# The projection's matmul behind the value products in a step of attention

## The diff under test

In each step the call that issues the projection's matmul moves from directly behind the scores to behind the value products. The condition on the last pair of heads is written with the step's number, since the loop over the value products sets `hp` anew.

```diff
                                          start=True, stop=True, tile_position=(64 * a, 0)
                                          ).then_inc(sc_mm, 1)
-                            if hp + 1 < HP:
-                                project(b, hp + 1, (i % 64) // 8, i % 8)
                         if i >= OUT_STEP:
...
                                                   start=(u % NT == 0),
                                                   stop=(u % NT == NT - 1))
                             mm.then_inc(pv_mm, 1)
+                        if i < UNITS - 64:
+                            project(b, i // 64 + 1, (i % 64) // 8, i % 8)
```

## The computation

```python
x = x + attn(layernorm(x))
x = x + ffn(layernorm(x))
# attn: q, k, v = split_heads(x @ Wq), split_heads(x @ Wk), split_heads(x @ Wv)
#       softmax(q @ k.T + position_bias) @ v, heads joined, @ Wo
# ffn:  bitlinear(gelu(bitlinear(x, w1)), w2)
```

## Baseline

| what | value |
|---|---|
| median of 3 runs | 2390.42 us (2388.68 to 2583.51) |
| span of the profiled execution, slowest core | 2395.0 us (cores 2369.5 to 2395.0) |
| TensorE matmul busy | 2267.8 us (95%) |
| ScalarE busy | 1526.5 us (64%) |
| VectorE busy | 1255.8 us (52%) |
| L952, exponential on ScalarE, x1024 | 1096.2 us, 1116 ns each |
| L782, scores, x2048 | 403.4 us, 389 ns each |
| L707, projection, x1024 | 384.3 us, 396 ns each |
| L812 and L818, value products, x1152 and x1280 | 327.7 and 348.4 us, 350 ns each |
| L1230, near multiplication on VectorE, x352 | 161.3 us, 460 ns each |
| mean granted TensorE clock, slowest core | 0.983 |

### Profiler output for the unedited kernel

How to read it: one execution, slowest core, us unless ns; L and a number is a source line. 1 busy time by engine, 2 the same in 40 slices (tenths; PEclk the granted TensorE clock), 3 DMA queues, 4 the chain that set the end, 5 groups by cost and what they waited for, 6 DMA issues and landing times.

```text
span 2395.0 us, 35811 instructions; the slowest of 8 cores (2369.5 to 2395.0 us)
## 1 busy us (share of the span) xinstructions
PE 2267.8 (95%) x10786; PEld 913.6 (38%) x10786; DVE 1255.8 (52%) x2489; ACT 1526.5 (64%) x1542; POOL 438.6 (18%) x600
## 2 busy tenths in 40 slices
PE   5998999999988999999999999999997999999997
PEld 2433333333323444444443333333332344444443
DVE  5356747777528778885323323323321775555431
ACT  4498899999974433333414999999997543333331
POOL 1002222222322111110110222222222211111000
PEclk9999999999989999999999999999999999999999
DMA  8256646655247566565650011110004664444432
GB/s 209 63 169 200 224 109 166 168 159 167 80 110 215 131 158 158 152 156 130 125 134 10 15 24 28 24 26 20 20 19 106 181 146 114 105 106 107 97 87 68
DMA packets 268247, 268.32 MB, mean 112 GB/s; under 512 B 196208, under 2 KB 217120, under 8 KB 267808
## 3 DMA queue, kind: packets, MB, share of 16 engines
q1 hardware_dynamic: 227360, 146.96, 24.8%
q0 software_dynamic: 39888, 117.61, 17.7%
q10 hardware_dynamic: 816, 1.47, 0.2%
HBM read 188.67 MB, written 47.69 MB: 99 GB/s over the span
## 4 chain that ended last, share of the span: by engine, by line
PE 80%; DMA 8%; DVE 3%; ACT 3%; issue 3%; POOL 1%; DVEq 1%; ACTq 0%; SPq 0%; POOLq 0%
PE PS L838 18%; PE PS L854 17%; PE PS L782 11%; PE PS L707 10%; PE PS L818 9%; PE PS L812 7%; PE PS L688 4%; PE PS L760 4%; ACT ew L952 3%; DMA rec_dram<-rec 2%; DMA den<-oTu 2%; DMA recB<-rec_dram 1%; DMA wv<-wv_in 1%; DVE oTu L1121 0%; DMA hm<-x_in 0%
## 5 line engine op out<-in xcount | busy, mean ns | idle before, releaser
L952 ACT ACTIVATE ew<-PS,shiftc 128x1024 bf16<-128x1024 f32 x1024 | 1096.2, 1116 | 89.8 <-PE PS L782 88.1
L962 ACT ACTIVATE h<-PS,zeroc,sxc 128x512 bf16<-128x512 f32 x256 | 197.4, 777 | 459.2 <-PE PS L854 459.0
L854 PE MATMUL PS<-w1q,xqT 128*128 128x512 fp8e4 x2048 | 452.3, 382 | 15.4 <-ACT h L962 15.4
L838 PE MATMUL PS<-w2q,hqT 128*128 128x512 fp8e4 x2048 | 446.6, 379 | 0.0
L782 PE MATMUL PS<-qT,kT 64*128 64x512 bf16 x2048 | 403.4, 389 | 32.1 <-ACT ew L952 28.9
L1230 DVE TENSOR_TENSOR ew<-ew,tab 128x436 bf16<-128x436 bf16 (+2 forms) x352 | 161.3, 460 | 443.9 <-ACT ew L952 443.3
L707 PE MATMUL PS<-ln1T,wqk 128*128 128x512 bf16 x1024 | 384.3, 396 | 8.4 <-ACT ln1T L891 8.4
L812 PE MATMUL PS<-ew,vd 128*65 128x512 bf16 (+3 forms) x1152 | 327.7, 350 | 27.8 <-DVE ew L1230 27.6
L818 PE MATMUL PS<-ew,vt 128*65 128x512 bf16 (+3 forms) x1280 | 348.4, 350 | 0.6 <-DVE oTu L1121 0.2
L854 PEld LDWEIGHTS PS<-w1q,xqT 128*128 128x128 bf16 x2048 | 201.2, 98 | 260.8 <-issue 23.1
L838 PEld LDWEIGHTS PS<-w2q,hqT 128*128 128x128 bf16 x2048 | 200.3, 98 | 241.7
(11 more groups left out here) (109 smaller groups left out, 1349.7 us busy)
## 6 DMA issues: line engine op xcount, KB each, us to landing
wch<-w1t_in SPq DMA_DIRECT2D x64, 512.0 KB, 4.5
wch<-w2t_in SPq DMA_DIRECT2D x64, 512.0 KB, 4.5
recB<-rec_dram POOLq DMA_DIRECT2D x64, 256.0 KB, 3.7
xo<-x_in POOLq DMA_DIRECT2D x32, 512.0 KB, 5.9
x_dram<-xo POOLq DMA_DIRECT2D x32, 512.0 KB, 3.2
xr<-x_dram POOLq DMA_DIRECT2D x64, 256.0 KB, 4.2
y_out<-xr POOLq DMA_DIRECT2D x64, 256.0 KB, 6.4
wqk<-wqk_in POOLq DMA_DIRECT2D x16, 512.0 KB, 6.9
```

The source lines that it names most:

```text
L838: mm = T.matmul(bank[4 + e], hqT[n % 2][:, j, :], w2q[:, j, 512 * e:512 * (e + 1)], start=(j == 0), stop=(j == 31))
L854: mm = T.matmul(bank[hg % 4], xqT[:, dc, 128 * t:128 * (t + 1)], w1q[:, hg, dc, :], start=(dc == 0), stop=(dc == 7))
L952: S.activation(out=ew[i % NEW].rearrange("p a c -> p (a c)"), in_=PS[:, 1024 * (i % 2):1024 * (i % 2 + 1)], func=AF.Exp, bias=shiftc, scal ...
L962: S.activation(out=h[n % 2][:, 512 * hg:512 * (hg + 1)], in_=bank[hg % 4], func=AF.Gelu, bias=zeroc, scale=sxc[:, n:n + 1]).then_inc(f1_ge ...
```

## A guess before measuring

The prediction took TensorE's 1.07 us attention step and ScalarE's exponential to limit the kernel in turns. The step stayed 0.32 + 0.52 + 0.23 = 1.07 us, lost shelter added 5 us: 2395 us, between 2380 and 2420 us.

## On the chip

The kernel now needs 0.78% more time.

The changed kernel takes 1.0078 times the time of the kernel before, 95% interval 1.0056 to 1.0099; its two undisturbed runs took 2408.51 and 2410.25 us against 2388.68 and 2390.42 us. Some runs of either kernel are lengthened by a lower TensorE clock on one die or both, and the ratio leaves these out. Timed again in a later experiment it took 1.0060 times as long, 1.0045 to 1.0074. So it is slower by 0.6 to 0.8%, some 14 to 19 us, clear of the noise.

What follows compares the result with a forecast made beforehand.

Steps and rivals of the forecast that it cites:

- What bounds the kernel: In attention, TensorE's step of about 1.07 us and ScalarE's exponential of 1,116 ns are about equal, taking turns as limit.
- A step that keeps its 1.07 us: TensorE's attention step: with the projection moved, 0.32 + 0.52 + 0.23 us again sum to 1.07 us.
- the first switch: From scores to a full-height product on TensorE: values start 0.32 us after the scores, as the projection does; same cost.
- The lost shelter: Values reach their wait for VectorE's near factors 0.23 us sooner and hold up the projection; estimated 5 us.
- The strongest way to a slower kernel: Near products of one batch, 176 of 352, each held up 0.23 us: 40 us; over 2% slower given 0.08.
- The forecast of no change that matters: Whole kernel: 2395 us, between 2380 and 2420 us; chance of staying within 2% 0.89.

## Afterwards

### Why the prediction was wrong

**Main cause.** The kernel became slower by 0.6 to 0.8%, and the larger part of it is that each step of attention with value products takes 13 ns more on TensorE. No running product hides the load of weights of the first full-height product after the score pair (two products side by side, each in one half of the array of 64 rows): in the records that load begins with its own product. Before the change this was the projection's, with 128 columns of weights; now it is a value product's, with 65, and such an open load of 65 columns takes longer than one of 128 (108 against 96 ns in the records). With the values' weights widened to 128 columns in the changed order, the step went back from 1089 to 1076 ns, attention from 1186.8 to 1176.5 us (both sequences, mean of the cores; 1174.5 before the change), and the time from 1.0060 or 1.0078 to 1.0027 times that of before. With the old order and a projection of only 65 columns the step was 1089 ns as well and the time 1.0034. A core has 896 steps with a projection, and 14 of 16 hold value products: 784 times 13 ns is about 10 us, as the widening gave back.

**What bounds the kernel: half right.** It was said that TensorE's step of 1.07 us and ScalarE's exponential are about equal, so that the two engines take turns as the limit. TensorE's half held: 13 ns more on it reached ScalarE in full, and 362 exponentials in 400 us became 358. But the 1,116 ns were the length of one exponential, and these overlap. With scores ready they start 1.00 us apart, so in most steps TensorE alone set the pace, some 7% slower than ScalarE could go.

**A step that keeps its 1.07 us: wrong, the failing step.** The forecast added the step up as 0.32 us from the scores to what follows, 0.52 for the values and 0.23 for the projection, in either order. It took the first switch, from the score pair to a full-height product, to cost the same whether the projection or the values follow, since both start 0.32 us after the scores. That distance is indeed about the same (319 and 316 ns). But a product's start in the records is not when its weights are in: the open load shows behind that start, in the distance to the next product, 227 ns behind a projection and 242 behind a value product. The sum moved the pieces about as if each kept its length; it measured 0.32 + 0.46 + 0.31 = 1.09 us. The row of the last pair of heads, where no projection goes ahead of the values, was taken as evidence and held the answer: its two value products, first behind the scores, span 0.62 us, against 0.59 us where the projection goes ahead of them.

The Trainium skill, page "TensorE: Matmul & The Clock Gate", section "Weight-path perf modes", states that the fast weight load needs the full 128 columns. The runs agree in that 128 columns load fastest: 96 ns, against 108 with 65 and 120 with 96. The same page, section "LDWEIGHTS (loading the stationary operand)", has a load's time rise with its columns, at columns/1.2 ns; an estimate by it is 54 ns for 65 columns and 107 for 128, so the changed order would be quicker. The runs show the opposite from 65 to 128 and agree only in the sign from 65 to 96; the measurement decides.

**The lost shelter, put at 5 us: about the right size, by another wait.** It was expected that value products waiting for VectorE's near factors would now hold up the projection, mostly while VectorE prepares the weights, in the first sequence. The wait for near factors did not grow: 23.2 us in the mean of the cores before and 22.5 after. What grew is the wait for VectorE's copies of the value sums. The step in which a new group of 16 units waits for them lasted 1567 ns in the first sequence before and 1673 to 1688 in all four runs with the changed order, but 1564 to 1585 in the three others with the old order; in the second sequence it was 1530 to 1570 in all of them. 28 such steps make about 3 us, in the half that was named. With wide weights, where the step is back at 1076 ns, the changed order still takes 1.0027 (1.0011 to 1.0043), about 6 us. These 3 us are part of it; where the others are stays open, as attention in its one traced execution grew by 2.0 us in all, and the old order with wide weights at 0.9996 says only that they are not the widening's. The strongest way to a slower kernel that was named, near products just in time and each delayed by 0.23 us, for 40 to 80 us, did not happen.

**The forecast of no change that matters:** the time of 2408.5 us lies within 2380 to 2420 us, and the ratio within 2%, but that is the width of the range and not the reasoning: the shift of 14 to 19 us is clear of the noise and three to four times the 5 us, and the term that is missing is the open load, which was put at nothing.

### What to carry to other kernels

When instructions change places on TensorE, don't add up their old distances: ask for each which load is hidden behind a running product and which stands open, above all next to a change between full and half height. Behind such a change put a product with a full 128 columns of weights, or widen a narrow one to 128 if the rows of PSUM below it are free; here the widening gave back some 10 us. Don't take the length of an instruction in the records for its pace: ScalarE's exponentials last 1.11 us and can follow each other at 1.00. Where one engine sets the pace, a dozen ns in a step repeated some 780 times is a measurable loss.

### What the hardware showed that was not expected

More weights load faster: as open loads, 128 columns took 96 ns, 65 took 108, and 96 took 120, with 128 rows of bf16 at a granted clock of 1.00. It matters only where the load is open: with the old order and the value products widened from 65 to 128 columns, behind the projection, their loads fell from some 115 to 98 ns, but two value products still followed each other at 216 ns and the time did not move (0.9996). And the change from full-height products to the score pair costs the same whichever product goes ahead: 312 ns from start to start against 216 between value products, so some 96 ns, behind a projection as behind a value product. The Trainium skill's page "TensorEngine Tiling (Array Packing)", section "Key Properties", says that changing the tiling mode drains the engine. The 96 ns don't contradict it, but the scores' own load, which begins with them, lasts 92 ns in the mean and isn't hidden either, and no run here separates the two.
